# Keys that lie once for row-tiled score matmuls, and a new order of steps, in a two-layer transformer block

## What was changed

The keys of the first self-attention lie once, in `k1`. A head's score matmul reads only the head's 32 rows of the queries and the keys, as a row tile of TensorE. The copies, the staging tile and the zeroing go. The maxima of the first self-attention are collected, transposed and added by groups of 4 heads, not by pairs of groups. The output of the cross-attentions' `av` goes to a ring bank, and each kind of attention has its own maxima and output tiles. The order is new throughout up to the second layer's first attention; in it the first half's experts start before the second half's cross-attention has ended.

```diff
-    turn ctx; kproj 0 0 0; qproj 0 1 0; kproj 0 1 1; maskr; qproj 0 0 0; ckproj 0; vproj 0; kproj 0 0 1; qproj 0 0 1;
-    qproj 0 1 1; max 0 0 1 *6; max 0 0 0 *16; max 0 0 1; mcols 0 0 0; max 0 0 1; mt 0 0 0; max 0 1 0 *2; unit 0 0 0;
...
-    unit 1 1 0; unit 1 1 1 *2; av 1 1 0; oev 1 1 0; normb moe 0; normc moe 0; turn moe 0; turn ctx1; otr 1 1 0;
-    av 1 1 1; oev 1 1 1; otr 1 1 1; route 0 0; fc1 0 0; rgate 0 0; aturn 1 1; fc1 0 0 *2; oproj 1 1; norma moe 1;
...
+    kproj 0 1 0; qproj 0 1 1; qproj 0 0 1; qproj 0 0 0; kproj 0 0 1; kproj 0 0 0; max 0 0 1 0; qproj 0 1 0;
+    max 0 0 0 0; vproj 0; max 0 0 0 0 *5; max 0 0 1 0; max 0 0 0 0 *2; mcols 0 0 0 0; max 0 0 0 1 *2; max 0 0 1 0;
+    mt 0 0 0 0; wsplit; max 0 0 1 0 *2; max 0 0 0 1; max 0 0 1 1; unit 0 0 0; max 0 0 0 1; max 0 0 1 1; max 0 0 0 1;
...
+    aturn 1 0; turn caq 1; oproj 1 0; norma moe 0; normb moe 0; normc moe 0; qproj 1 1 0; qproj 1 1 1; turn moe 0;
+    max 1 1 0 *2; resid 1 1; max 1 1 0; route 0 0; wsplit; fc1 0 0 *2; max 1 1 1 *2; watt 2; rgate 0 0; max 1 1 0;
+    fc1 0 0; mcols 1 1 0; max 1 1 1; fc1 0 0; max 1 1 1; mt 1 1 0; fc1 0 0; unit 1 1 0; mcols 1 1 1; mt 1 1 1;
+    fc2 0 0; unit 1 1 1; fc2 0 0; unit 1 1 1; fc2 0 0; unit 1 1 0; fc2 0 0; av 1 1 0; av 1 1 1; oev 1 1 0; oev 1 1 1;
+    otr 1 1 0; fc1 0 0; otr 1 1 1; fc2 0 0; aturn 1 1; fc1 0 0; oproj 1 1; norma moe 1; gturn 0 0; normb moe 1;
...
-                if s[0] == "kproj" and s[1] == 0 and s[3] == 1:
...
-                    for j in range(GH):
-                        rj = slice(R * j, R * (j + 1))
-                        sp.dma_start(k_m[rj, 2 * gp:2 * gp + 2, j, :].bitcast(f32),
-                                     k_st[gp][rj, :, :].bitcast(f32)).then_inc(k_moved[gp], 16)
...
-            for gp in (1, 0):
-                for g in range(2):
-                    pool.memset(k_m[:, 2 * gp + g, :, :].bitcast(f32), 0.0).then_inc(zeros_ready[gp], 1)
...
-                            pe.matmul(bank[:, :], q[a][:, 2 * gp + g, q0 + t * 128:q0 + (t + 1) * 128],
-                                      k_m[:, 2 * gp + g, j, :], start=True, stop=True).then_inc(bank_written, 1)
...
+                            rj = slice(R * j, R * (j + 1))
+                            pe.matmul(bank[:, :], q[a][rj, 2 * gp + g, q0 + t * 128:q0 + (t + 1) * 128],
+                                      k1[rj, 2 * gp + g, :], start=True, stop=True).then_inc(bank_written, 1)
...
+                    if a == 0 and u % 4 == 0:
+                        wait_done(pe, ("mt", a, h, gp, u // 4))
...
-                                keys, p = k_m[:, g, j, kb * 128:(kb + 1) * 128], 128
...
+                                rj, p = slice(R * j, R * (j + 1)), 128
+                                keys = k1[rj, g, kb * 128:(kb + 1) * 128]
...
-                            ins = pe.matmul(ps_o[R * j:R * (j + 1), 0:nq], vals, pr, start=g == 0 and kb == 0,
...
+                            ins = pe.matmul(out[R * j:R * (j + 1), 0:nq], vals, pr, start=g == 0 and kb == 0,
...
+                    if a == 0:
+                        dst = q[a][:, 2 * gp + s[4], queries(a, h)]
+                        dve.tensor_tensor(dst, bank[:, 0:nq], dst.bitcast(f32), ALU.add).then_inc(bank_done, 1)
+                        continue
```

More of the change, by code:

```diff
@@ L67, with item_before, max_groups @@
          (2, 0, 0), (2, 0, 1), (3, 0, 0), (3, 0, 1)]
-ITEM = {it: i for i, it in enumerate(ITEMS)}
+SAME_KIND = {it: [o for o in ITEMS if o[0] % 2 == it[0] % 2] for it in ITEMS}
+ITEM = {it: SAME_KIND[it].index(it) for it in ITEMS}
 FILL = 256
 def n_max(a):
-    return {0: 2 * HT * GH, 1: 2 * HT, 2: 2 * HALVES * GH, 3: 2}[a]
+    return {0: HT * GH, 1: 2 * HT, 2: 2 * HALVES * GH, 3: 2}[a]
+def item_before(it, n):
+    return SAME_KIND[it][ITEM[it] - n] if ITEM[it] >= n else None
+def max_groups(it):
+    return [it + (g,) for g in range(2)] if it[0] == 0 else [it]
 def n_units(a):
@@ L102 @@
[L102 to L106, removed]
@@ L117 @@
[L117 to L121, removed]
@@ L122 @@
-    max 2 0 0 *10; max 2 0 1; mcols 2 0 0; max 2 0 1; mt 2 0 0; kproj 2 1 1; max 2 0 1 *2; unit 2 0 0 *2;
-    max 2 0 1 *6; wload *3; max 2 0 1 *2; mcols 2 0 1; cvproj 1; unit 2 0 0 *2; mt 2 0 1; vproj 2; ckproj 1;
-    unit 2 0 1 *2; av 2 0 0; unit 2 0 1; av 2 0 0; oev 2 0 0; unit 2 0 1; av 2 0 1 *2; oev 2 0 1; otr 2 0 0;
+    resid 0 0; resid 0 1; norma sa; maskr; normb sa; normc sa; norma ctx; turn sa; normb ctx; kproj 0 1 1;
+    kproj 0 1 0; qproj 0 1 1; qproj 0 0 1; qproj 0 0 0; kproj 0 0 1; kproj 0 0 0; max 0 0 1 0; qproj 0 1 0;
@@ new lines @@
+    av 0 0 0; max 0 1 0 0; unit 0 0 1; max 0 1 0 1; mt 0 0 1 1; max 0 1 1 0; unit 0 0 1; max 0 1 0 0; unit 0 0 1;
+    max 0 1 0 1; av 0 0 0; max 0 1 1 0; max 0 1 0 0; oev 0 0 0; unit 0 0 1 *2; wsplit; max 0 1 0 1; max 0 1 0 0;
+    av 0 0 1; max 0 1 0 0; max 0 1 0 1; max 0 1 1 0; unit 0 0 1 *2; max 0 1 0 0; av 0 0 1; max 0 1 0 0 *2;
+    max 0 1 1 0; mcols 0 1 0 0; unit 0 0 1; av 0 0 1; max 0 1 0 1 *3; av 0 0 1; mt 0 1 0 0; otr 0 0 0; oev 0 0 1;
+    wsplit; mcols 0 1 0 1; max 0 1 1 0; unit 0 1 0; otr 0 0 1; max 0 1 1 0; unit 0 1 0 *2; mt 0 1 0 1; max 0 1 1 0;
@@ new lines @@
+    aturn 0 0; max 0 1 1 0; unit 0 1 0 *2; mcols 0 1 1 0; max 0 1 1 1; normc ctx; max 0 1 1 1; av 0 1 0; wsplit;
+    mt 0 1 1 0; max 0 1 1 1; unit 0 1 0; oproj 0 0; turn ctx; norma caq 0; max 0 1 1 1; unit 0 1 0; max 0 1 1 1;
+    normb caq 0; unit 0 1 0; max 0 1 1 1; av 0 1 0; normc caq 0; max 0 1 1 1; unit 0 1 1 *2; ckproj 0; av 0 1 0 *2;
+    oev 0 1 0; turn caq 0; unit 0 1 1; max 0 1 1 1; unit 0 1 1; av 0 1 1; wsplit; mcols 0 1 1 1; mt 0 1 1 1;
+    qproj 1 0 0; qproj 1 0 1; unit 0 1 1; av 0 1 1; unit 0 1 1; max 1 0 0 *2; unit 0 1 1; max 1 0 0 *2; unit 0 1 1;
@@ new lines @@
+    fc1 0 0; mcols 1 1 0; max 1 1 1; fc1 0 0; max 1 1 1; mt 1 1 0; fc1 0 0; unit 1 1 0; mcols 1 1 1; mt 1 1 1;
+    fc2 0 0; unit 1 1 1; fc2 0 0; unit 1 1 1; fc2 0 0; unit 1 1 0; fc2 0 0; av 1 1 0; av 1 1 1; oev 1 1 0; oev 1 1 1;
+    otr 1 1 0; fc1 0 0; otr 1 1 1; fc2 0 0; aturn 1 1; fc1 0 0; oproj 1 1; norma moe 1; gturn 0 0; normb moe 1;
+    normc moe 1; fc2 0 0; fc1 0 0; fc2 0 0; turn moe 1; fc2 0 0; gbias 0 0; fc1 0 1; turn x1 0; route 0 1; fc1 0 1;
+    rgate 0 1; fc1 0 1; qproj 2 0 0; wload; fc2 0 1 *2; fc1 0 1; wload; fc2 0 1; fc1 0 1; wload; gturn 0 1;
@@ new lines @@
+    fc2 0 1 *2; qproj 2 0 1; fc1 0 1; kproj 2 1 0; gbias 0 1; fc1 0 1 *2; kproj 2 0 0; fc2 0 1 *3; max 2 0 0;
+    max 2 0 1; turn x1 1; max 2 0 0 *2; max 2 0 1; max 2 0 0 *3; wload; max 2 0 1; max 2 0 0; max 2 0 1; wload;
+    max 2 0 0; max 2 0 1; kproj 2 0 1; kproj 2 1 1; max 2 0 1 *3; max 2 0 0 *6; max 2 0 1; resid 2 0; max 2 0 0;
+    max 2 0 1; max 2 0 0; mcols 2 0 0; watt 3; max 2 0 1 *2; mt 2 0 0; max 2 0 1; wload; ckproj 1; unit 2 0 0;
+    max 2 0 1 *2; unit 2 0 0; max 2 0 1; mcols 2 0 1; vproj 2; unit 2 0 0; mt 2 0 1; wload; unit 2 0 0; av 2 0 0;
@@ L150, in numbered, with in_ring @@
     return {s: i for i, s in enumerate(s for s in PLAN if s[0] in kinds)}
+def in_ring(s):
+    return s[0] in RING_KINDS or s[0] == "av" and not is_self(s[1])
 ORD = {}
@@ L157 @@
 EARLY = [("kproj", 0, 0, 0), ("kproj", 0, 0, 1), ("qproj", 0, 0, 0), ("kproj", 0, 1, 0)]
-RING = {s: i for i, s in enumerate(s for s in PLAN if s[0] in RING_KINDS and s not in EARLY)}
+RING = {s: i for i, s in enumerate(s for s in PLAN if in_ring(s) and s not in EARLY)}
 WIDE = numbered("unit", "fc1")
@@ L171 @@
 ACCUMULATED = [s for s in PLAN if s[0] in ("fc2", "gbias")]
-ITEMS_ENDED = {s: sum(o[0] == "av" and o[-1] == n_av(o[1]) - 1 for o in PLAN[:i]) for i, s in enumerate(PLAN) if s[0] == "fill"}
+SELF_AV = {s: i for i, s in enumerate(s for s in PLAN if s[0] == "av" and is_self(s[1]))}
+SELF_OEV = {s: i for i, s in enumerate(s for s in PLAN if s[0] == "oev" and is_self(s[1]))}
+SELF_ITEMS = list(dict.fromkeys(s[1:4] for s in SELF_AV))
+ITEMS_ENDED = {s: sum(o in SELF_AV and o[-1] == n_av(o[1]) - 1 for o in PLAN[:i]) for i, s in enumerate(PLAN) if s[0] == "fill"}
 MLO = {s: i for i, s in enumerate(s for s in PLAN if s[0:2] == ("turn", "moe"))}
@@ L213, in build @@
         q = [sb("q", [128, NG, S], f32r)] * 4
[L214 to L217, removed]
+        k1 = sb("k1", [128, NG, S], f32r)
+        q1_m = sb("q1_m", [128, NG, GH, 128], f32r)
         kc = [sb(f"kc{L}", [128, NG, SP], f32r) for L in range(2)]
@@ L221, in build @@
         vc_aug = [sb(f"vc_aug{L}", [SE, H, 32]) for L in range(2)]
-        m_raw = [sb(f"m_raw{i}", [128, HT, 2, GH]) for i in range(2)]
-        m_cols = sb("m_cols", [128, HT, 2, 128], f32r)
+        m_raw = [[sb(f"m_raw{k}{i}", [128, HT, 2, GH]) for i in range(2)] for k in range(2)]
+        m_cols = sb("m_cols", [128, 2, HT, 2, 128], f32r)
         P = [sb(f"P{i}", [128, 2, S]) for i in range(PRING)]
-        o_sb = [sb(f"o_sb{i}", [128, HT * 128]) for i in range(2)]
-        rden = [sb(f"rden{i}", [128, HT * GH * 2]) for i in range(2)]
```

(89 more changed lines are left out.)

53 lines of the change are left out of this document (26 added, 27 removed).

## What the kernel has to compute

```python
scores = jnp.einsum('bqhd,bkhd->bhqk', q, k) / jnp.sqrt(jnp.float32(dh))
attn = jax.nn.softmax(scores, axis=-1)
out = jnp.einsum('bhqk,bkhd->bqhd', attn, v)
...
q = _ln(latents, sa_ln_g, sa_ln_b)
x = latents + _mha(q, q, sa_in_w, sa_in_b, sa_out_w, sa_out_b)
qc = _ln(x, ca_q_ln_g, ca_q_ln_b)
kv = _ln(tokens, ca_kv_ln_g, ca_kv_ln_b)
x = x + _mha(qc, kv, ca_in_w, ca_in_b, ca_out_w, ca_out_b)
return _fuse_moe(x, moe_ln_g, moe_ln_b, router_w, router_b, e_fc1_w, e_fc1_b, e_fc2_w, e_fc2_b)
```

## Where the time went without the edit

| what | before |
|---|---|
| time of the profiled execution | 256.46 us |
| its span on the slowest core | 254.7 us |
| TensorE matmul busy | 226.4 us (89%) |
| VectorE busy | 153.7 us (60%) |
| ScalarE busy | 124.2 us (49%) |
| row reductions of the maxima, line 985 | 96, 51.8 us, 594 ns each |
| score matmuls for the maxima, line 666 | 64, 29.1 us, 550 ns each |
| transposed score matmuls, line 735 | 128, 21.3 us, 296 ns each |
| probabilities times values, line 765 | 384, 21.5 us, 349 ns each |
| key copies by DMA | 8, 128 KB in all, 2.4 us to landing |

### Its profile

How to read it: one execution, slowest core, us unless ns; L and a number is a source line. 1 busy time by engine, 2 the same in 40 slices (tenths; PEclk the granted TensorE clock), 3 DMA queues, 4 the chain that set the end, 5 groups by cost and what they waited for, 6 DMA issues and landing times. The chain is left out here.

```text
span 254.7 us, 4848 instructions; the slowest of 8 cores (250.2 to 254.7 us)
## 1 busy us (share of the span) xinstructions
PE 226.4 (89%) x1784; PEld 183.3 (72%) x1784; DVE 153.7 (60%) x497; ACT 124.2 (49%) x247; POOL 44.7 (18%) x67
## 2 busy tenths in 40 slices
PE   5688898999999997798999999999968988787991
PEld 5576345766676755465999999999757768666991
DVE  4428998998866397585461162764498613535225
ACT  3069001657778836438734554852106842325740
POOL 2099586710000031001000100000000151001000
PEclk9979655999999999979899999999999999999998
DMA  7923865500000003000030033460100000000000
GB/s 156 272 67 82 177 227 165 176 3 1 3 0 3 0 3 106 0 0 3 0 107 1 3 127 122 151 178 32 53 1 3 0 3 0 0 3 1 4 0 10
DMA packets 7391, 14.28 MB, mean 56 GB/s; under 512 B 883, under 2 KB 1736, under 8 KB 7368
## 3 DMA queue, kind: packets, MB, share of 16 engines
q1 hardware_dynamic: 7368, 13.97, 19.3%
HBM read 12.86 MB, written 0.07 MB: 51 GB/s over the span
## 5 line engine op out<-in xcount | busy, mean ns | idle before, releaser
L539 ACT ACTIVATE P<-ps_sc 128x1024 f32<-128x1024 f32 (+2 forms) x46 | 43.6, 986 | 35.8 <-PE ps_sc L735 35.5
L985 DVE TENSOR_REDUCE m_raw<-ps_ring 128x1 f32<-128x512 f32 (+1 forms) x96 | 51.8, 594 | 5.6 <-PE ps_ring L666 2.8
L549 ACT ACTIVATE P<-ps_sc,cols 128x256 f32<-128x256 f32 (+1 forms) x96 | 33.6, 450 | 28.2 <-PE ps_sc L837 23.7
L850 PE MATMUL ps_ring<-w,P 128*128 128x128 f32 x320 | 38.1, 275 | 0.0
L850 PEld LDWEIGHTS ps_ring<-w,P 128*128 128x128 f32 x320 | 36.9, 192 | 0.2
L666 PE MATMUL ps_ring<-k_m,q 128*128 128x512 f32 x64 | 29.1, 550 | 1.8 <-DVE q L942 1.3
L1119 DVE SCALAR_TENSOR_TENSOR x<-ps_ring,comb,x 128x128 f32<-128x128 f32 x39 | 12.2, 347 | 27.5 <-PE ps_ring L850 26.4
L496 ACT ACTIVATE hi_part<-ps_ring,cols 128x256 fp32r<-128x256 f32 (+2 forms) x40 | 17.9, 518 | 17.2 <-PE ps_ring L626 8.4
L666 PEld LDWEIGHTS ps_ring<-k_m,q 128*128 128x128 f32 x64 | 13.5, 228 | 12.1 <-DVE m_raw L985 7.3
L765 PE MATMUL ps_of<-P,v_aug 128*32 128x256 f32 (+1 forms) x384 | 21.5, 349 | 0.2 <-ACT P L539 0.2
L735 PEld LDWEIGHTS ps_sc<-q,k_m 128*128 128x128 f32 x128 | 18.7, 196 | 3.9 <-ACT P L539 1.3
(11 more groups left out here) (158 smaller groups left out, 359.9 us busy)
## 6 DMA issues: line engine op xcount, KB each, us to landing
w<-in_w SPq DMA_DIRECT2D x24, 256.0 KB, 3.2
watt<-in_watt SPq DMA_DIRECT2D x4, 512.0 KB, 5.3
w_raw<-in_w SPq DMA_DIRECT2D x8, 256.0 KB, 3.4
k_m<-k_st SPq DMA_DIRECT2D x8, 128.0 KB, 2.4
rows<-in_rows SPq DMA_DIRECT2D x1, 896.0 KB, 8.6
watt<-in_watt SPq DMA_DIRECT2D x4, 128.0 KB, 5.3
w_raw<-in_mask SPq DMA_DIRECT2D x2, 256.0 KB, 8.9
x<-in_x SPq DMA_DIRECT2D x1, 256.0 KB, 3.3
```

Of the source, the lines that this page charges most:

```text
L539: act.activation(P[t % PRING][0:p, :, 0:w], ps_sc[t % 2][0:p, :, 0:w], ACT.Exp, scale=float(HD) ** -0.5, **hidden_keys).then_inc(wide_done, 1)
L549: ins = act.activation(dst, src, ACT.Gelu, bias=col(COL_B1 + (L * E + e) * NC + c))
L850: ins = pe.matmul(bank[:, i * 128:(i + 1) * 128], hidden(P[t % PRING], L, c)[:, i * 128:(i + 1) * 128], w, start=c == 0, stop=c == NC - 1)
L985: dve.tensor_reduce(m_raw[i % 2][:, t, g, j:j + 1], bank[:, 0:S if a == 0 else S // HALVES], AX.X, ALU.max).then_inc(bank_done, 1)
```

## Forecast, written ahead of the run

VectorE was taken to bound the kernel where the change acts first, with TensorE carrying a backlog from 50 to 70 us. Gains of 8 + 1 + 3.4 = 12.4 us led to 244.5 us, range 237 to 252 us.

## On the chip

New time over old: 1.031, so slower.

The changed kernel takes 266.39 us (median of 6 executions, 263.78 to 280.22), the kernel before 257.22 us beside it. The ratio is 1.031, with a 95% interval of 1.025 to 1.036; executions in which one die was disturbed are left out of the ratio, but not of the median (the three undisturbed ones took 263.78, 265.49 and 267.3 us). It is slower, where 244.5 us was forecast.

What follows compares the result with a forecast made beforehand.

Steps and rivals of the forecast that it cites:

- the way to the other side: 32-row matmuls and thinner mixing keep TensorE's clock low until about 60 us, gelu and exp queue behind tables: 261 us, chance 0.05.
- the overlap of the row tiles: Score matmuls of the first self-attention: row tiles may overlap, counted as 1 us since VectorE needs 39 us for reductions anyway.
- The early start: First self-attention: exponentials start about 11 us earlier, of which 8 us are left after the added score matmuls.
- the projections: Before the first reductions: no key copies or zeroing, and a later ckproj, bring the reductions forward by an estimated 3 us.
- the grouped maxima: First self-attention: first exponentials follow 10 reductions instead of 23, 13 x 0.61 us = 8 us earlier.
- 8 us were to be left at the end of this attention: First self-attention: about 11 us of earlier exponentials, less 3 us of TensorE work, leaves a gain of 8 us.
- more score matmuls: TensorE's full stretch in the first self-attention: 13 more score matmuls there cost an estimated 3 us.
- The experts' overlap: From 110 to 120 us: starting four fc1 steps there returns about 6 us, less 2.6 us of table loads: 3.4 us.
- The two more table loads: Cost of starting the first half's experts early: two more table loads, 2.6 us.

## Review

### Why the kernel became slower, and why 244.5 us was wrong

**The main cause is the 32-row matmuls, by TensorE's clock.** The prediction let TensorE keep its upper level from the moment its work was dense, as in the kernel before, with no term for the clock in its sum, and named a clock that stays low until about 60 us only as the way to the other side, at 261 us and with a chance of 0.05. That is the step that failed: on the slowest core the clock stayed low until 85 us but for one short stretch, and the time was 266.39 us. With the new order and nothing else changed but the rows of the score matmuls, 128 in place of 32, the granted clock from 45 to 85 us was 1.00 on all cores instead of 0.54 to 0.77, and the kernel took 254.76 us instead of 266.39. With the old order and 32 rows it took 263.92 us, at about 0.6, where the kernel before had 0.98 to 1.00. With 64 rows both clock (0.81 to 1.00) and time (258.50 us) lay between. It is not idle time: with all heads on the same 32 rows TensorE was busy for 40.00 us of 40, and the clock was 0.50 on every core. Nor is it the changes between tile shapes: 61 more of them in the kernel with 128 rows left the clock at 1.00. Nor is it how much of the operands is zero: in the kernel before, the keys of a full-row matmul were zero in 96 of the 128 rows, and the clock was 0.98 to 1.00. The weight loads and the matmuls changed their rows together in every run, so which of the two counts is open, and so is why.

**The clock accounts for the loss.** In one execution of the changed kernel, which took 267.3 us, the core with a mean clock of 0.934 over its span took 248.6 us and the one with 0.840 took 265.5 us, on the same instructions. In three executions of the kernel with 128 rows the cores took 249.0 to 253.2 us at mean clocks of 0.940 to 0.968. So the core of the changed kernel that kept its clock was not behind them; it is one core, of an execution that has no trace.

These runs therefore differ from a rule of busy time alone. The Trainium skill, in "TensorE: Matmul & The Clock Gate", Part 1, says that the clock is set by how busy the engine has been; here it was busy for 40.00 us of 40 at 0.50 and for 39.4 us at 1.00, and what differed was how many of its rows the matmuls used. The measurement decides.

**Where the half clock bites.** The prediction counted 1 us for the overlap of the row tiles. At half clock the overlap about pays for the clock in the score matmuls: two tiles share the 0.213 us that 256 columns take at 1.2 GHz, and a full-row matmul of the kernel before took 0.118 us at 2.4 GHz. The other matmuls pay in full. The 16 matmuls of probabilities with values take 1.94 us instead of 1.07, and on the slowest core 10 of the 16 such groups ran at half clock: an estimate of 10 x 0.87 = 8.7 us. With 32 rows the slowest core started its last score matmul 9.0 us later than with 128 (96.1 against 87.1 us). The Trainium skill, in "TensorE: Matmul & The Clock Gate", "Why this matters for your kernels", says that a lone 32-row matmul takes as long as a 128-row one and that the gain is in concurrency. The traces agree: at half clock the matmuls of 256 columns stood 0.213 us apart both with 32 rows and no overlap and, at 43 us of the kernel before, with 128, and 22 us were lost when the overlap was taken away.

**The tile changes, which the prediction left out.** Where full-row matmuls were added between row tiles, the trace of the core with the full clock has 0.209 us from a full-row matmul to a 32-row one and 0.22 us from the first full-row matmul behind a change to the second, against 0.118 us between two full-row ones elsewhere. So a change costs 0.09 us ahead of it and 0.10 us behind it at the upper level. The Trainium skill states it in "TensorEngine Tiling (Array Packing)", Key Properties: changing the tiling mode drains TensorE. This trace agrees. A score step is four score matmuls that feed the exponentials. With 61 more changes between the first and the last of the 32 score steps, and 32 small matmuls, the kernel with 128 rows went from 254.76 to 265.70 us, 0.17 us for each change. The changed kernel has 21 more changes than the one with 128 rows, an estimate of 21 x 0.17 = 3.6 us, and its overlap pays for them when the clock is up: with 64 rows, the same 49 changes and the full clock, that stretch took 51.5 us instead of 52.4 to 52.7.

**The early start came, but gave a third of what was forecast.** The prediction had the exponentials start about 11 us earlier, 3 by the projections and 8 by the grouped maxima. The first reduction starts 3.1 us earlier (25.2 to 22.1 us on the median core), as forecast. The first exponentials start 8.5 us earlier (43.3 to 34.8 us), since the grouping took away fewer reductions than was counted: 26 reductions ran ahead of them before, not 23, and 16 do now, not 10, on the slowest cores. The ten fewer are 10 x 0.61 = 6.1 us, against 5.4 us measured. The step from there failed: 8 us were to be left at the end of this attention, after 3 us for more score matmuls there. In the kernel with the new order and 128 rows, at full clock, the last score matmul for the exponentials starts 2.7 us earlier (89.3 to 86.6 us). TensorE, not VectorE, sets this end. The stretch from the first to the last score step grew from 47.3 to 52.6 us. Its score matmuls for maxima went from 38 to 47, by 9 and not by the 13 of the prediction: 9 x 0.236 = 2.1 us. Another 11 matmuls moved into it, 8 of them the projection of the context's keys. That the rest is the low clock of its first part (0.81 from 34 to 45 us) and steps newly mixed in is only argued.

**The experts' overlap was sized well, then given back.** The prediction had 3.4 us from starting the first half's experts beside the second half's cross-attention. With 128 rows, the last fc1 of layer 0 starts 7.1 us earlier than before, of which 2.7 came from the attention: 4.4 us for this step. The two more table loads came as counted (five on that line of the kernel instead of three). But the new order put the second layer's maxima wholly behind the experts. The prediction did not look at that stretch at all. VectorE's timeline, of the kernel before and then of the kernel with the new order and 128 rows:

```profile
163.92 0.41 DVE L985 TENSOR_REDUCE m_raw<-ps_ring 128x1 f32<-128x256 f32 x1
...
194.56 2.79 DVE L985 TENSOR_REDUCE m_raw<-ps_ring 128x1 f32<-128x256 f32 x8 [0.34 <-PE ps_ring L676]
```

```profile
175.03 0.75 DVE L1005 TENSOR_REDUCE m_raw<-ps_ring 128x1 f32<-128x256 f32 x2
...
183.22 5.24 DVE L1005 TENSOR_REDUCE m_raw<-ps_ring 128x1 f32<-128x256 f32 x13
...
195.43 0.42 DVE L1005 TENSOR_REDUCE m_raw<-ps_ring 128x1 f32<-128x256 f32 x1 [0.76 <-PE ps_ring L686]
```

Before, 5 of these 32 reductions ran ahead of the last fc1; with the new order none did, and the first came 7 us behind it. From the last fc1 to the first filler matmul behind the second layer's self-attention the kernel before took 32.1 us on the median core, the new order 38.4 us with 128 rows and 37.5 us with 32. So 6.3 of the 7.1 us were lost again. No run put this part of the order back alone, so how much it costs beside the clock there (0.70 on core 2 of the changed kernel from 195 to 205 us) is open:

```profile
core 2: us, PE busy (x) PEld busy (x) DVE busy (x) ACT busy (x) POOL busy (x), PEclk, DMA share, GB/s
195.00:205.00 10.00, 8.90 (x43) 7.92 (x43) 7.85 (x24) 4.19 (x7) 2.12 (x3) 0.70 0.01 2
```

**The sum.** The forecast was 8 + 1 + 3.4 = 12.4 us of gain. The order as a whole is worth 257.43 - 254.76 = 2.7 us with full rows, of which the median core's span shows 1.0 us. Going to 32 rows costs 266.39 - 254.76 = 11.6 us by the medians and about 11 us by the ratios, 1.031 and 0.988. So the sum missed by its size in the order (2.7 us where 11.4 were forecast) and by a term that it did not have, the clock. The kernel with 128 rows sums over heads and needs neither the copies nor the zeroing of masked keys, so a correct kernel with the new order and masked keys was not timed; that its gain would be 2.7 us at most is argued, not shown.

### What to carry to other kernels

Before packing small matmuls into row tiles, ask what clock the rest of the stretch lives on: here the score matmuls overlapped as hoped, and the matmuls beside them ran at half speed. Test it by one edit that changes only the rows in use and read the granted clock core by core, since the time is the slowest core's. When an order moves work earlier, read the end of each later stage too: of 7.1 us gained by the last fc1 only 0.8 was left behind the second layer's self-attention.

### What the runs showed of the hardware that was not expected

- In the new order TensorE, busy for 38.8 us or more of 40, had a granted clock of 0.50 without overlap and 0.54 to 0.77 with it where the score matmuls used 32 rows, 0.81 to 1.00 with 64 and 1.00 with 128.
- The cores of one launch part ways: in one launch of the changed kernel the mean clocks were 0.840 to 0.934 and the spans 265.5 to 248.6 us. In one launch of the kernel with added full-row work, core 5 had 1.00 and core 4 had 0.54 from 45 to 85 us, and their spans were 269.1 and 302.9 us.
- Four more full-row matmuls ahead of each step of four row-tiled ones did not bring the clock up reliably: in the profiled launch seven of eight cores stayed at 0.50 to 0.74 from 45 to 85 us.
- A change between full-row and 32-row matmuls costs about 0.17 us at the upper level (10.9 us for some 64 changes). With 64-row tiles and the full clock, half of the overlap more than paid for 21 more changes.
